# Attention step: the order of turned weights, scores and maxima on TensorE and VectorE

### Which function is being tuned?

```python
head_r = (_pos_emb(rpos) @ Wr).reshape(-1, D_V, N_HEADS)
hq = (q @ Wq).reshape(Bq, Lq, D_K, N_HEADS)
hk = (k @ Wk).reshape(Bq, Lk, D_K, N_HEADS)
hv = (v @ Wv).reshape(Bq, Lk, D_V, N_HEADS)
attn = jnp.einsum('bidn,bjdn->bijn', hq, hk)
attn = attn + jnp.take_along_axis(b_full, idx[None, :, :, None], axis=2)   # b_full = hq . head_r
attn = attn + jnp.einsum('bjdn,d->bjn', hk, ub_w)[:, None, :, :] + d_full[idx][None]
attn = jnp.where(attn_mask[..., None], -INF, attn / jnp.sqrt(D_MODEL))
attn = jax.nn.softmax(attn, axis=2)
out = jnp.einsum('bijn,bjdn->bidn', attn, hv) * jax.nn.sigmoid(q @ head_w)[:, :, None, :]
```

### What does the change do?

In each attention step two pairs of operations trade places. TensorE turns the weights of pair s - 3 first and computes the scores of pair s - 2 second; VectorE evicts the turned weights first and takes the maxima second. No instruction is added, removed or resized, and no semaphore wait is changed.

```diff
             for s in range(STEPS):
+                if s >= VALUES:
+                    for k in pair(s - VALUES):
+                        turned_out(k)
                 if SCORES <= s < NP + SCORES:
                     for k in pair(s - SCORES):
                         maximum(k)
-                if s >= VALUES:
-                    for k in pair(s - VALUES):
-                        turned_out(k)
                 if SCORES <= s < NP + SCORES:
...
             for s in range(STEPS):
-                if SCORES <= s < NP + SCORES:
-                    scores(s - SCORES)
                 if s >= VALUES:
                     for k in pair(s - VALUES):
                         turn(k)
+                if SCORES <= s < NP + SCORES:
+                    scores(s - SCORES)
                 if s < NP:
                     relative(s)
```

### What did one profiled run look like?

The page is one execution under the profiler, slowest core; times in us unless marked ns, Lnnn a source line. Parts: engine busy times, 40 slices in busy tenths (PEclk is TensorE's granted clock), DMA queues, the critical chain, the costliest instruction groups (busy, mean ns, idle before and its releaser), DMA issues.

```text
span 379.4 us, 6247 instructions
## 1 busy us (share of the span) xinstructions
PE 344.2 (91%) x2038; PEld 249.8 (66%) x2038; DVE 293.3 (77%) x1104; ACT 204.4 (54%) x511; POOL 91.3 (24%) x76
## 2 busy tenths in 40 slices
PE   0987999999995987989999999879978999899997
PEld 0463688687865654568787787648778644794477
DVE  7649999999999954588999999998997656713321
ACT  1574965666554345577776777646673445213310
POOL 2470000000000014222243322323220028704810
PEclk9999999999999898799999999996998999899999
DMA  7800000000000007000000010000000082009200
GB/s 246 298 0 2 0 1 3 1 2 1 2 1 0 3 0 194 0 3 2 1 2 1 20 55 25 3 1 2 0 2 1 15 221 73 0 19 243 74 2 28
DMA packets 14608, 14.62 MB, mean 39 GB/s; under 512 B 4016, under 2 KB 10736, under 8 KB 14576
## 3 DMA queue, kind: packets, MB, share of 16 engines
q1 hardware_dynamic: 14432, 14.23, 13.0%
q10 hardware_dynamic: 144, 0.00, 0.0%
HBM read 13.67 MB, written 0.56 MB: 37 GB/s over the span
## 4 chain that ended last, share of the span: by engine, by line
DVE 38%; PE 31%; ACT 18%; issue 8%; POOL 3%; DMA 2%; SPq 0%; DVEq 0%; POOLq 0%; ACTq 0%
ACT region L596 8%; ACT region L581 8%; PE ps L1330 7%; DVE upd L777 5%; DVE terms L802 5%; DVE terms L773 5%; PE ps L1315 5%; PE ps L1313 5%; DVE region L768 4%; DVE region L808 4%; DVE region L874 3%; DVE nmax L844 3%; PE ps L1279 3%; DVE region L781 2%; DVE region L880 2%
## 5 line engine op out<-in xcount | busy, mean ns | idle before, releaser
L596 ACT ACTIVATE region<-ps,nmax 128x120 f32<-128x120 f32 x128 | 44.1, 370 | 42.8 <-DVE nmax L844 42.8
L422 POOL TENSOR_TENSOR region<-region 128x512 f32<-128x512 f32 x31 | 39.3, 1268 | 96.5 <-DVE region L880 96.5
L581 ACT ACTIVATE region<-ps,relb 64x512 f32<-64x512 f32 x64 | 43.6, 682 | 4.8 <-PE ps L1235 3.6
L387 POOL TENSOR_TENSOR rs<-var,neg_half 128x4 f32<-128x4 f32 x10 | 10.3, 1030 | 145.4 <-DVE var L688 145.2
L1279 PEld LDWEIGHTS ps<-hvo,region 120*128 120x128 f32 x256 | 32.1, 203 | 17.8 <-DVE region L886 17.3
L1279 PE MATMUL ps<-hvo,region 120*128 120x128 f32 x256 | 34.4, 291 | 8.9 <-DVE region L886 8.9
L987 DVE TENSOR_TENSOR region<-hk,ps 128x512 f32<-128x512 f32 x28 | 19.2, 685 | 26.6 <-ACT hk L609 26.6
L1248 PEld LDWEIGHTS ps<-turn_s,region 128*128 128x128 f32 x256 | 36.6, 206 | 1.7 <-issue 0.7
L1248 PE MATMUL ps<-turn_s,region 128*128 128x120 f32 x256 | 36.0, 288 | 0.0
L495 ACT ACTIVATE region<-ps 128x512 f32<-128x512 f32 x32 | 32.6, 1134 | 5.4 <-PE ps L1106 5.4
L1170 PE MATMUL ps<-region 128*128 128x128 f32 (+1 forms) x144 | 30.8, 383 | 4.2 <-DVE region L781 4.1
(11 more groups left out here) (144 smaller groups left out, 656.1 us busy)
## 6 DMA issues: line engine op xcount, KB each, us to landing
hvo<-pw_rows SPq DMA_DIRECT2D x8, 256.0 KB, 5.1
region<-in_W SPq DMA_DIRECT2D x2, 512.0 KB, 4.4
hvo<-pw_rows SPq DMA_DIRECT2D x4, 224.0 KB, 4.1
hvo<-pw_rows SPq DMA_DIRECT2D x4, 192.0 KB, 4.2
hvo<-pw_rows SPq DMA_DIRECT2D x4, 160.0 KB, 4.5
xs<-in_x SPq DMA_DIRECT2D x2, 256.0 KB, 3.1
region<-in_Wk SPq DMA_DIRECT2D x1, 512.0 KB, 6.9
region<-in_consts SPq DMA_DIRECT2D x1, 512.0 KB, 7.3
```

The lines of the kernel that those rows point to most:

```text
L422: nc.gpsimd.tensor_tensor(wrot[:, k % 4, :], wrot[:, k % 4, :], wsw[:, k % 2, :], ALU.add).then_inc(w_ready, 1)
L581: ins = nc.scalar.activation(wsw[r:r + 64, k % 2, :], ps[64 - r:128 - r, w_bank(k), :], ACT.Identity, bias=relb[64 - r:128 - r, n:n + 1])
L596: ins = nc.scalar.activation(pbuf[:, k % 4, b, :], ps[:, S_BANK + k % 2, b * J:(b + 1) * J], ACT.Exp, bias=nmax[:, c:c + 1], accum_out=rsu ...
```

### How fast was the old version?

| what | value |
|---|---|
| time, median of 3 runs | 380.82 us (379.45 to 381.45) |
| the profiled execution's own time | 381.23 us |
| its span in the profile | 379.4 us |
| TensorE matmul busy | 344.2 us (91%) |
| VectorE busy | 293.3 us (77%) |
| ScalarE busy | 204.4 us (54%) |
| GpSimd busy | 91.3 us (24%) |
| chain that ended last | VectorE 38%, TensorE 31%, ScalarE 18% of the span |
| ScalarE exponentials (L596), idle before them | 42.8 us, for VectorE's maxima (L844) |

### What happened to the run time?

Slower: a run takes 4.0% more time than it did.

| | before | after |
|---|---|---|
| time, median | 381.03 us (379.45 to 381.45) | 396.01 us (395.73 to 396.89) |
| ratio after / before | | 1.0405, 95% interval 1.037 to 1.044 |
| span of the profiled execution | 379.4 us | 394.0 us |
| first maxima begin at | 158.66 us | 157.62 us |
| last maxima begin at | 291.85 us | 307.98 us |

The account below looks back on a forecast made before the run. The prediction took the ring through VectorE and ScalarE, not TensorE, to bound each attention step; fourteen steps at 1.2 us give 16.8 us, and its sum was 380.8 + 16.7 = 397.5 us, range 393 to 401.5.

Parts of the forecast that it names:

- the ring and not TensorE sets the step: Attention steps: maxima, exponentials, swaps, second sines and cosines, next maxima take 8.20 us with no wait; TensorE only looks full.
- The way in which the time would have stayed at 380.5 us: Attention steps: TensorE's full stream sets 8.20 us and earlier eviction keeps it fed, nothing lost; within 0.5% given 0.03.
- 1.2 us for each step: Fourteen attention steps: two copies put into the ring ahead of the maxima, 14 x 1.2 = 16.8 us.
- TensorE does not bind in the new order: Attention steps: scores end some 8.5 us after the maxima began, next maxima after 9.4; TensorE idles about 1.2 us.
- The last step: Last step with scores: turning waits for the scaled rows and delays the scores by about 1 us.
- What comes back behind the last maxima: After the last scores: part of the 1 us returns, as turning no longer precedes the values and first expert products.
- The sum: Whole kernel: 380.8 + 16.7 = 397.5 us, range 393 to 401.5; slower given 0.96.

### Why was the prediction right?

**The main cause.** The kernel went from 381.0 to 396.0 us because the two copies of turned weights (2 x 0.6 us on VectorE) were moved into a ring of waits, ahead of the maxima: maxima on VectorE, exponentials and swapped copies on ScalarE, second sines and cosines on VectorE, next maxima. The step grew from 8.20 to 9.40 us. VectorE's order alone, with TensorE's as before, gave 9.39 us a step and 393.3 us; moving one of the two copies behind the first maxima gave 8.80 us a step and 388.2 us; an additional copy behind the maxima gave 8.20 us a step and 380.9 us. The Trainium skill (PSUM — Partial Sum Buffer, Engine vs sequencer instructions) says that the queues of ScalarE and VectorE are strictly first in, first out. By that rule the maxima cannot overtake copies that stand ahead of them, ready scores or not, and the trace agrees: in one step of the changed kernel the scores ended at 222.64, the copies ran from 222.24 on, and the maxima began at 223.44.

**That the ring and not TensorE sets the step: right.** In the kernel before, TensorE was 56.39 of 57 us busy, which looks like a limit. With only VectorE's order changed the step was 9.39 us all the same, and TensorE waited in it: a full engine can be one that is only just not the limit. The way in which the time would have stayed at 380.5 us, that TensorE is the limit and the earlier eviction keeps it fed, did not happen.

**1.2 us for each step: right.** Twelve of the thirteen steps from 3 to 15 gained 1.19 to 1.20 us; in step 14 it was 0.90, where VectorE in the kernel before had been waiting 0.22 us for scores, after a stretch at the lower TensorE clock.

**That TensorE does not bind in the new order: right in steps 3 to 15, not in step 16.** The end of the scores was forecast some 8.5 us after the previous maxima began, and the next maxima after 9.4. In the changed kernel the scores ended 222.64 - 214.04 = 8.60 us after them, with 0.8 us to spare; with TensorE's order changed alone the step came to 8.63 us. In step 16 the spare time was not enough. Timeline of the changed kernel there:

```profile
292.38 0.65 PE L1267 MATMUL ps<-ident,region 128*120 128x128 f32 x4 [1.73 <-DVE region L860]
...
293.75 1.09 PE L1267 MATMUL ps<-ident,region 128*120 128x128 f32 x4 [0.72 <-DVE region L860]
...
295.03 1.90 PE L1248 MATMUL ps<-turn_s,region 128*128 128x120 f32 x8
...
298.15 1.16 PE L1253 MATMUL ps<-hk,region 64*128 64x120 f32 x16
...
299.33 1.22 DVE L844 TENSOR_REDUCE nmax<-ps 128x4 f32<-128x480 f32 x2 [0.80 <-PE ps L1253]
```

After the wait for the scaled rows TensorE ran at the lower of its two clocks: the four batches of rotated scores of one unit took 1.90 us against 1.05, and the maxima waited 0.80 us. The step grew by 2.07 us where 1.2 was forecast, and the 0.87 us between belong to this stretch at the lower clock. From the second turning to the end of the scores TensorE took 5.56 us here (293.75 to 299.31) and 3.91 us in the next step, at the full clock. With 3.91 us here too, an estimate, the scores would have ended at 297.66, before the copies did (298.54). TensorE had waited the same 1.73 us ahead of the turning in steps 13 and 15 (until 257.29 and 280.98), and the clock stayed full there. So that wait alone does not decide it, and whether the new order makes the lower clock likelier was not separated. With TensorE's order as in the changed kernel but one copy behind the first maxima, step 16 ran at the full clock and took 8.80 us, as long as its other steps.

**The last step: the loss was there, but hidden.** It was forecast to lose about 1 us, as TensorE now waits for the scaled rows and turns the weights before it computes the last scores. Between these two traces it lost nothing, 8.65 us against 8.85: there it was the kernel before that had a stretch at the lower clock. The changed kernel, at the full clock:

```profile
302.67 0.65 PE L1267 MATMUL ps<-ident,region 128*120 128x128 f32 x4 [0.48 <-DVE region L860]
304.04 0.65 PE L1267 MATMUL ps<-ident,region 128*120 128x128 f32 x4 [0.72 <-DVE region L860]
...
307.88 2.05 PE L1279 MATMUL ps<-hvo,region 120*128 120x128 f32 x16
...
307.98 1.22 DVE L844 TENSOR_REDUCE nmax<-ps 128x4 f32<-128x480 f32 x2 [0.38 <-PE ps L1253]
```

The order of before at the full clock is found in the kernel with one more copy behind the maxima; its last step took 288.87 - 281.36 = 7.51 us, and its maxima began when the scores ended (287.69 + 1.16 = 288.85):

```profile
287.69 1.16 PE L1255 MATMUL ps<-hk,region 64*128 64x120 f32 x16
...
288.87 1.22 DVE L844 TENSOR_REDUCE nmax<-ps 128x4 f32<-128x480 f32 x2
```

(VectorE had ended its other work, the added copy with it, at 288.74.) With the clock full on both sides the last step is thus 8.65 - 7.51 = 1.14 us longer, which is the loss forecast; there is one trace on each side. The -0.20 us above came about because the kernel before lost 1.34 us of its last step to the lower clock. The busy times before and after the last maxima (stretch, length, PE, PEld, DVE, ACT, POOL, clock, DMA share, GB/s), first of the kernel before:

```profile
283.00:291.85 8.85, 7.78 (x59) 7.27 (x59) 6.43 (x29) 3.08 (x17) 1.26 (x1) 0.81 0.00 0
291.85:379.40 87.55, 82.81 (x398) 53.87 (x398) 39.37 (x98) 27.54 (x59) 31.83 (x26) 0.98 0.28 73
```

the changed kernel:

```profile
289.06:307.98 18.92, 15.27 (x124) 13.68 (x122) 14.20 (x43) 9.26 (x38) 2.54 (x2) 0.91 0.00 1
307.98:394.00 86.02, 82.16 (x390) 52.87 (x390) 38.11 (x96) 27.55 (x59) 31.87 (x26) 0.98 0.28 74
```

the kernel with VectorE's order alone changed:

```profile
288.53:306.08 17.55, 14.34 (x127) 12.64 (x126) 14.03 (x42) 9.25 (x38) 2.54 (x2) 1.00 0.00 1
306.08:390.40 84.32, 80.24 (x389) 50.90 (x387) 38.17 (x97) 27.55 (x59) 31.85 (x26) 1.00 0.28 76
```

and the kernel with one more copy behind the maxima:

```profile
288.87:375.10 86.23, 81.46 (x398) 52.25 (x398) 40.51 (x100) 27.54 (x59) 31.78 (x26) 1.00 0.28 74
```

**What comes back behind the last maxima: under-sized, and put down to the wrong cause.** The forecast let part of that 1 us come back, since the turning no longer stands before the values and the first expert products. Measured were 87.55 us from the last maxima to the end before and 86.02 us after, 1.53 us less, at a mean granted clock of 0.98 in both. VectorE's order is enough for it, without the turning moved: with that alone changed the stretch was 84.32 us, 1.91 us under the 86.23 us of the order of before with the added copy (some 0.6 us), both at a mean clock of 1.00. The copies no longer stand behind the last maxima, so the product with the values (L1279) need not wait for them. In the changed kernel it began 0.10 us before the last maxima (307.88 against 307.98); in the kernel before it began 1.87 us after them (291.85), having waited 0.89 us for the copies:

```profile
293.72 2.05 PE L1279 MATMUL ps<-hvo,region 120*128 120x128 f32 x16 [0.89 <-DVE region L886]
```

**The sum.** Forecast: 16.7 us more, 397.5 us. That is the fourteen steps of 1.2 us alone (16.8): the loss of about 1 us in the last step, less a part, was named and not added, and with it the forecast would have been up to 1 us higher. Measured: 17.17 us more from first to last maxima, 1.04 us back before and 1.53 us back behind, so 14.6 us in the span and 15.0 in the time, 396.0 us. That 17.17 us is so near to 16.7 is in part luck with the clock: it added 0.87 us in step 16 of the changed kernel, and in the kernel before it lengthened the last step by 1.34 us and step 14 by some 0.3, an estimate. Without the three it is 17.9 us, which is 14 x 1.2 and the 1.14 us of the last step. The 1.04 us before the first maxima are no effect of the order, as the same instructions run there. TensorE at that place in the kernel before:

```profile
154.47 1.90 PE L1248 MATMUL ps<-turn_s,region 128*128 128x120 f32 x8
```

and in the changed kernel:

```profile
154.37 1.05 PE L1248 MATMUL ps<-turn_s,region 128*128 128x120 f32 x8
```

The same scores took 1.90 us at the lower clock and 1.05 us at the full one; it rose a little earlier. In the six kernels traced (the two, and the four variants of the experiments) the first maxima began between 157.24 and 158.66 us.

### What carries over to other kernels?

Look for the ring that closes a step and ask of each instruction whether it stands in it or in a wait beside it: the same 0.6 us copy was free behind the maxima and cost its full time in front of them. An engine that is 99% busy, as TensorE was here, may still not be the limit; check whether the first instruction of the ring begins the moment its own engine is free, or the moment its input is ready. On an in-order engine, put first what another engine is waiting for, and put what only feeds slack under the wait; where both must be early, put one ahead and one behind: here that halved the loss, 0.6 us a step against 1.2.

### What did the runs show of the hardware?

TensorE's clock lengthened single steps by up to 1.3 us, and not the same steps in every trace. Between the first maxima and the last, the kernel before was at the lower clock from about 256 to 262 us (a wait of 3.21 us ended at 256.53) and from 286 to 289 us, the changed kernel from 266 to 270 us (a wait of 1.87 us ended at 266.37) and from 294 to 297 us, and the kernel with VectorE's order alone changed from 266 to 269 us; with one copy behind the first maxima, and with one more copy in the order of before, there was no such stretch. The stretch behind the last maxima was 84.3 to 89.1 us in the six traces, at a mean granted clock of 1.00 to 0.96. So a difference of a few us between two of these kernels needs the lengths of the steps beside the time; in steps 3 to 10 they repeat within 0.03 us in each trace.

In steps 3 to 9 the second cosines take 1.24 to 1.25 us where the first take 0.68, in all six kernels, and this 0.56 us stands in the ring. A GpSimd addition (1.27 us) begins in the meantime: in the changed kernel at 220.50, so it ends at 221.77, and the second cosines end at 222.32, 0.55 us after it. The Trainium skill (SBUF — State Buffer, SBUF: two separate sides) says that a VectorE instruction with two SBUF inputs and a GpSimd one that reads SBUF cannot have their common port pair at once, and the later waits for the whole of the other. The trace agrees with that in its times; no run took the addition away, so the cause is argued and not shown.
